# A Mamba and expert-routing kernel on one core: VectorE's work items of a step, set behind the next step's dBu products and ahead of its scans

## Chip, core and metric

The kernel runs on one core of a Trainium2 chip. The metric is the time of one execution on the device in microseconds (us), lower is better. TensorE is PE in the profile, VectorE is DVE, ScalarE is ACT, GpSimd is POOL, SyncE is SP.

## What is computed

Four sequences of 512 tokens with 128 features pass a Mamba block and then a layer of 8 experts of which each token uses one:

```
h  = layernorm(layernorm(x))
xz = in_proj(h);  u = silu(conv4(x part));  z = the other part
dt, Bm, Cm = x_proj(u);  dt = softplus(dt_proj(dt) + bias)
dA  = exp(dt[..., None] * A);  dBu = (dt * u)[..., None] * Bm      # 16 states for each of 256 channels
h_t = dA_t * h_(t-1) + dBu_t                                       # scan over 512 tokens
y   = (sum over states of h * Cm + u * D) * silu(z);  x1 = x + h_input + out_proj(y)
e   = argmax over 8 centroids;  out = x1 + gated(expert e of layernorm(x1))
```

## The kernel before, in words

**Steps.** The scan is cut into 64 steps, n = 16 b + s: sequence b (0 to 3) and state s (0 to 15). The 256 channels are two halves c of 128 partitions, the 512 tokens lie along the free axis. Each engine has its own instruction stream, written out by hand, and runs it strictly in order; semaphores tie the streams together.

**One step.** ScalarE makes dA by an exponential (`decay`, L964), two steps ahead. dBu comes to the PSUM banks in one of two ways. In a *plain* step TensorE spreads the row of Bm over 128 partitions into bank psB (`spread_B`, L618), and VectorE multiplies it with dt*u, once per half, into the two psX banks (`inject`, L1227). In a *token* step (`by_token`: s odd and from 3 on, from 5 on in the first sequence, not step 63) ScalarE weighs the transposed dt*u (`weigh`, L989), and TensorE transposes the result (`turn_dBu`, L650), half 0 into psB, half 1 into a psX bank. VectorE then has no product to make in that step. In both, VectorE runs the two scans (`scan`, L1238), GpSimd multiplies each with Cm (`read_out`, L1488), and TensorE adds the products up in psY, two steps later (`sum_state`, L657). So plain and token steps alternate, but for steps 0, 1 and 2 of a sequence, all plain.

**What TensorE does in a step n**, in this order: if step n+1 is a token step, its half 0 (waits for the dBu of step n, since psB must be free, and for ScalarE's weighing); the sum of step n-2; half 1 of the token step (waits for the first scan of step n, which frees the bank); else the spreading for step n+1 behind the sum, which after a token step waits for that step's first scan; then its items.

**Items.** A table (`FRONT`, `TAIL`, `agenda`) gives other work to steps: the front of the next sequence (`front_moments`, `front_norm`, `front_low`, `front_rounding` on VectorE; convolution, projections, softplus elsewhere) and the tail of the sequence before (`tail_x1` L1267 with its moments, `tail_norm` up to xe at L1284, `tail_choose` from L1291, `tail_rank`, `route` up to te, `tail_gate`, `tail_b2`), as well as the experts' tiles. `steps(n, have)` issues those items of step n that an engine has. An item often needs one of an earlier step on another engine: xe of step 24 is transposed by TensorE in step 25 (L706), copied by ScalarE in step 25 (L1002), ahead of the softplus activations of steps 25 and 26 (L934 to L945) and of the weighing for step 29 (L989, issued in step 27). In sequence 1's steps 16 to 31 VectorE's items stand at steps 22, 23, 24, 27, 29, 30 and 31; sequence 2's, 16 steps on, are the same with `route` added at step 45; in sequence 3 they stand at 48, 54, 56, 59, 61 (with a `route`) and 62.

**The place of the change.** VectorE's main loop of the kernel before issued for each n: the products if step n is plain, the two scans, `tail_yz` at s = 2, the items. Behind the 64 steps the last expert tiles run until step 140.

Of the kernel before, what the change touches and what calls it, by code (L numbers as in the profile page):

```python
# [29 lines left out]
def build(nc, x, ln_gamma, ln_beta, in_proj_w, conv_w, conv_b, x_proj_w, dt_proj_w, dt_proj_b, A_log, D,  # L30
          out_proj_w, centroids, ln_g, ln_b, w1, b1, w2, b2, out):
    B, L, DM = x.shape
    DI, NS = A_log.shape
# [18 lines left out]
    LAG = 2  # L52
# [22 lines left out]
    with ctx:  # L75
# [210 lines left out]
        LAST = 140  # L286
# [71 lines left out]
        for g in range(NG):  # L358
            done = turn_at[FIRST[g + 1] - 1] + 3
# [7 lines left out]
        def by_token(n):  # L367

            return (n % NS % 2 == 1 and n % NS >= (5 if n < NS else 3) and n < B * NS - 1)
# [3 lines left out]
        def turned_before(n):  # L373

            return sum(i < n for i in TURNED)

        def spread_before(n):

            return n - turned_before(n)
# [5 lines left out]
        def dBu_bank(n, c):  # L385

            if by_token(n):
                return psX[lead[n]] if c else psB
            return psX[lead[n] ^ c]

        def steps(n, have):

            for name, i in agenda[n]:
                if name in have:
                    have[name](i)
# [688 lines left out]
        def _(dve):  # L1084
# [125 lines left out]
            def front_dtu(b):  # L1210

                dve.wait_ge(S["dt_ok"], b + 1)
                dve.wait_ge(S["u_ok"], 2 * b + 2)
                dve.tensor_tensor(dtu[b % 2][:, :, :], dt[b % 2][:, :, :], u[:, :, :], ALU.mult)\
                   .then_inc(S["dtu_ok"], 1)

            def inject(n):
                b, s = divmod(n, NS)
                if s == 0:
                    dve.wait_ge(S["dtu_ok"], b + 1)  # L1220
                dve.wait_ge(S["Bb_mm"], spread_before(n) + 1)
                for c in range(NC):
                    if n:
                        dve.wait_ge(S["h_ok"], NC * (n - 1) + c + 1)
                    elif c == 0:
                        dve.wait_ge(S["bc_ok"], 1)
                    dve.tensor_tensor(dBu_bank(n, c)[:, :], dtu[b % 2][:, c, :], psB[:, :], ALU.mult).then_inc(S["dBu_ok"], 1)  # L1227

            def scan(n):
                if n >= AHEAD:  # L1230
                    dve.wait_ge(S["hC_ok"], NC * (n - AHEAD + 1))
                for c in range(NC):
                    if by_token(n):
                        dve.wait_ge(S["turned_mm"], NC * turned_before(n) + c + 1)
                    else:
                        dve.wait_ge(S["dBu_ok"], NC * spread_before(n) + c + 1)
                    dve.wait_ge(S["dA_ok"], NC * n + c + 1)
                    dve.tensor_tensor_scan(hs[n % AHEAD][:, c, :], dA[n % AHEAD][:, c, :], dBu_bank(n, c)[:, :], 0.0,  # L1238
                                           ALU.mult, ALU.add).then_inc(S["h_ok"], 1)

            def last_readout():

                n = B * NS - 1
                dve.wait_ge(S["h_ok"], NC * (n + 1))
                dve.wait_ge(S["sum_mm"], n - AHEAD + 1)
                dve.wait_ge(Cb_in[n // PAIR % RING], 16 * (n // PAIR // RING + 1))
                dve.tensor_tensor(hC[n % AHEAD][:, 1, :], hs[n % AHEAD][:, 1, :], Cb[n // PAIR % RING][:, n % PAIR, :],
                                  ALU.mult).then_inc(S["last_ok"], 1)

            def tail_yz(b):  # L1250
                dve.wait_ge(S["sum_mm"], (b + 1) * NS)
                dve.wait_ge(S["zs_ok"], 2 * b + 2)
                if b:
                    dve.wait_ge(S["yzT_mm"], 2 * b)
                for i in range(2):
                    t = dve.tensor_tensor(yz[:, 2 * i:2 * i + 2, :], psY[:, 2 * i:2 * i + 2, :],
                                          zs[b % 2][:, 2 * i:2 * i + 2, :], ALU.mult)
                t.then_inc(S["yz_ok"], 1)
# [106 lines left out]
            def finish(b):  # L1365

                dve.wait_ge(S["b2_ok"], b + 1)
                for j in range(TB):
# [5 lines left out]
            have = dict(tail_moments=tail_x1, tail_norm=tail_norm, tail_choose=tail_choose,  # L1374
                        tail_sigm=tail_gate, tail_place=tail_rank, route=route, tail_b2=tail_b2,
                        finish=finish, front_moments=front_moments, front_norm=front_norm, front_low=front_low,
                        front_rounding=front_rounding)
# [6 lines left out]
            front_rounding(0)  # L1384
            first_steps()
            front_dtu(0)
            for n in range(LAST + 1):
                if n < B * NS:
                    if not by_token(n):
                        inject(n)  # L1390
                    scan(n)
                if NS < n < B * NS and n % NS == LAG:
                    tail_yz(n // NS - 1)
                if n == B * NS:
                    last_readout()
                    tail_yz(B - 1)
                steps(n, have)


# [149 lines left out]
```

## Time and profile before

| | us |
|---|---|
| median of 3 runs | 436.55 |
| lowest, highest | 431.81, 436.68 |
| profiled execution, its own time | 435.48 |
| profiled execution, span of the profile | 433.5 |
| VectorE busy in the span | 301.0 (69%) |
| TensorE busy in the span | 310.6 (72%) |
| ScalarE busy | 284.8 (66%) |
| GpSimd busy | 225.0 (52%) |
| mean granted TensorE clock, share of full speed | 0.841 |

The span is the stretch from the first to the last recorded instruction; 2.0 us of the execution lie around it. Step 0 begins at 40 us, the last scan ends at 349.5 us, and the rest is the tail of sequence 3 and the expert tiles. A timeline row gives start, length, engine, line, operation, what is written and read, the count of merged instructions and, in brackets, the engine's idle time before it with what ended it. Times are those of the span.

### The profile page before, as it was taken

What the parts mean: (1) busy time and instruction counts of PE and PEld (TensorE: products, weight loads), DVE (VectorE), ACT (ScalarE), POOL (GpSimd) and SP (SyncE); (2) the same over time, 40 slices, a digit from 0 to 9 for tenths busy, and PEclk for the clock granted to TensorE, in tenths of its full rate; (3) what the DMA queues carried; (4) which work ended last, traced back from release to release, by engine and by line L of the source; (5) the groups of instructions that cost most, each with busy time, mean ns of one, the idle gap of its engine ahead of it and who ended that gap; (6) DMA issues with size and microseconds to landing.
All of it is one profiled execution on the core that took longest, in us unless ns stands there. A gap on an engine that the chain in (4) does not pass through costs nothing. (4 is left out here: it accounts for less than half of the span.)

```text
span 433.5 us, 6638 instructions
## 1 busy us (share of the span) xinstructions
PE 310.6 (72%) x1940; PEld 256.8 (59%) x1940; DVE 301.0 (69%) x577; ACT 284.8 (66%) x632; POOL 225.0 (52%) x200
## 2 busy tenths in 40 slices
PE   3871397895658978675897770859988888967970
PEld 2430384674555746564575570748978888866870
DVE  5237984767897899999789999886799853312001
ACT  3259656879946795984479595427999646744760
POOL 5000374385955657694565668886455730171303
PEclk9995689869869985685998657758999999999995
DMA  7954211031222202111120210173432155255632
GB/s 208 349 153 145 73 51 48 2 101 49 57 65 72 76 22 80 48 48 48 57 91 8 93 49 6 38 257 111 170 123 99 69 170 168 81 157 174 208 116 56
DMA packets 36562, 43.31 MB, mean 100 GB/s; under 512 B 3034, under 2 KB 26051, under 8 KB 36528
## 3 DMA queue, kind: packets, MB, share of 16 engines
q1 hardware_dynamic: 34528, 40.33, 28.5%
q0 software_dynamic: 1200, 2.30, 1.8%
q8 instruction: 17, 0.28, 0.3%
q10 hardware_dynamic: 800, 0.27, 0.2%
q14 instruction: 17, 0.14, 0.1%
HBM read 25.99 MB, written 7.08 MB: 76 GB/s over the span
## 5 line engine op out<-in xcount | busy, mean ns | idle before, releaser
L1488 POOL TENSOR_TENSOR hC_room<-hs_room,Cb 128x512 f32<-128x512 f32 x127 | 158.6, 1272 | 121.3 <-DVE hs_room L1238 111.6
L1238 DVE TENSOR_TENSOR_SCAN hs_room<-dA,psX 128x512 f32<-128x512 f32 x102 | 119.6, 1202 | 9.6 <-PE psX L650 9.2
L657 PE MATMUL psY<-ident,hC_room 128*128 128x128 f32 x512 | 84.3, 320 | 0.0
L657 PEld LDWEIGHTS psY<-ident,hC_room 128*128 128x128 f32 x512 | 74.2, 169 | 9.0 <-issue 7.6
L650 PE MATMUL psB<-ident,dBuT 128*128 128x128 f32 x104 | 21.5, 343 | 37.8 <-ACT dBuT L989 22.4
L989 ACT ACTIVATE dBuT<-dtuT,BT 128x256 f32<-128x256 f32 x104 | 44.2, 502 | 5.2 <-PE psX L650 5.2
L618 PE MATMUL psB<-parts,pick 96*128 96x512 bf16 x38 | 16.8, 443 | 39.9 <-DVE psX L1227 34.0
L964 ACT ACTIVATE dA<-room,Aneg 128x512 f32<-128x512 f32 x64 | 42.4, 714 | 2.7 <-DVE hs_room L1238 2.5
L964 ACT ACTIVATE dA<-dt,Aneg 128x512 f32<-128x512 f32 x64 | 42.8, 727 | 1.7 <-DVE hs_room L1238 1.6
L650 PEld LDWEIGHTS psB<-ident,dBuT 128*128 128x128 f32 x104 | 14.9, 173 | 46.0 <-ACT dBuT L989 28.5
L786 PE MATMUL psF<-w_raw,hh 128*128 x296 | 40.6, 281 | 1.3 <-ACT room L1050 0.6
L1037 ACT ACTIVATE hh<-psU,w1s 128x128 f32<-128x128 f32 x104 | 29.8, 378 | 14.4 <-PE psU L777 14.4
L786 PEld LDWEIGHTS psF<-w_raw,hh 128*128 128x128 f32 x296 | 36.6, 194 | 2.9 <-issue 2.4
L1370 DVE SCALAR_TENSOR_TENSOR base<-xe,gate,base 128x128 f32<-128x128 f32 x16 | 4.6, 347 | 44.1 <-DMA xe<-y_tiles,slot 44.1
L1238 DVE TENSOR_TENSOR_SCAN hs_room<-dA,psB 128x512 f32<-128x512 f32 x26 | 31.3, 1204 | 4.7 <-issue 3.1
L1499 POOL DMA_INDIRECT x_tiles<-xe,slot x16 | 15.6, 978 | 34.2 <-DVE slot L1346 28.9
L1028 ACT ACTIVATE xsT<-psF,w1s 128x128 f32<-128x128 f32 x37 | 17.5, 474 | 22.9 <-issue 11.5
L1227 DVE TENSOR_TENSOR psX<-room,psB 128x512 f32<-128x512 f32 x38 | 24.4, 686 | 10.1 <-PE psB L618 10.1
L1508 POOL DMA_INDIRECT xe<-y_tiles,slot x16 | 15.3, 954 | 30.9 <-DMA y_tiles<-hC_room 14.4
L1227 DVE TENSOR_TENSOR psX<-dtu,psB 128x512 f32<-128x512 f32 x38 | 24.3, 685 | 8.6 <-PE psB L618 8.4
L618 PEld LDWEIGHTS psB<-parts,pick 96*128 96x128 bf16 x38 | 3.9, 102 | 43.8 <-issue 42.3
L777 PE MATMUL psU<-xsT,w1s 128*128 128x128 f32 x208 | 28.3, 280 | 0.4 <-ACT xsT L1028 0.4
(248 smaller groups left out, 588.7 us busy)
## 6 DMA issues: line engine op xcount, KB each, us to landing
Cb<-c_rows SPq DMA_DIRECT2D x32, 512.0 KB, 3.7
w1s<-w_raw SPq DMA_DIRECT2D x37, 259.0 KB, 2.4
w_raw<-in_L_ffn_w_dram SPq DMA_DIRECT2D x16, 256.0 KB, 5.9
x_tiles<-xe SPq DMA_DIRECT2D x7, 256.0 KB, 4.2
room<-x_tiles SPq DMA_DIRECT2D x5, 256.0 KB, 3.4
y_tiles<-room SPq DMA_DIRECT2D x5, 256.0 KB, 3.1
xt<-in_L_attn_x_dram SPq DMA_DIRECT2D x4, 256.0 KB, 3.5
out_dram<-base SPq DMA_DIRECT2D x8, 128.0 KB, 1.9
```

The source lines that it names most:

```text
L618: pe.matmul(psB[:, :], pick[:, s:s + 1].broadcast_to([3 * BC, P]), parts[b % 2][:, :], start=True, stop=True).then_inc(S["Bb_mm"], 1)
L650: t = pe.transpose(dBu_bank(n, c)[:, j * P:(j + 1) * P], dBuT[:, j, c, :], ident[:, :])
L657: t = pe.matmul(psY[:, j, c * P:(c + 1) * P], src[:, c, j * P:(j + 1) * P], ident[:, :], start=first and j % 2 == 0 and c == 0, stop=True, ...
L777: t = pe.matmul(up_bank(m)[:, j * P:(j + 1) * P], w1s[m % STAGES][:, j * P:(j + 1) * P], xsT[m % 2][:, :], start=(j == 0), stop=(j == NF - ...
L786: t = pe.matmul(psF[1][:, P:P + DM], hh[m % 2][:, j, :], w2T[:, bass.ds(expert[m], 1), j, :], start=(j == 0), stop=(j == NF - 1))
L964: act.activation(dA[n % AHEAD][:, c, :], dt[b % 2][:, c, :], ACT.Exp, scale=Aneg[:, c, s:s + 1])\
L989: t = act.activation(dBuT[:, j, :, :], dtuT[:, :, j, :], ACT.Copy, scale=BT[b % 2][:, j, s:s + 1])
L1028: act.activation(xsT[m % 2][:, :], turn_bank(m)[:, 0:P], ACT.Identity, scale=w1s[m % STAGES][:, F + NF:F + NF + 1], bias=w1s[m % STAGES][: ...
L1037: act.activation(hh[m % 2][:, j, :], up_bank(m)[:, j * P:(j + 1) * P], ACT.Relu, bias=w1s[m % STAGES][:, F + j:F + j + 1]).then_inc(S["rel ...
L1227: dve.tensor_tensor(dBu_bank(n, c)[:, :], dtu[b % 2][:, c, :], psB[:, :], ALU.mult).then_inc(S["dBu_ok"], 1)
L1238: dve.tensor_tensor_scan(hs[n % AHEAD][:, c, :], dA[n % AHEAD][:, c, :], dBu_bank(n, c)[:, :], 0.0, ALU.mult, ALU.add).then_inc(S["h_ok"], 1)
L1488: pool.tensor_tensor(hC[n % AHEAD][:, c, :], hs[n % AHEAD][:, c, :], Cb[n // PAIR % RING][:, n % PAIR, :], ALU.mult).then_inc(S["hC_ok"], 1)
```

## The change

VectorE's stream alone is written in another order. A counter `done` tells up to which step its items are issued. They are issued only in plain steps, behind the two products and ahead of the two scans: those of all steps that are still due. So the items of a step before a plain one move behind that step's products; the items of a step before a token step wait for two scans more, and for the products of the plain step behind it. Those of steps 62 and 63 stand behind the last read-out. The tables and the streams of PE, ACT, POOL and SP are as they were.

```diff
+            done = 0
+            for n in range(B * NS):
+                if not by_token(n):
+                    inject(n)
+                    while done < n and n < B * NS - 1:
+                        steps(done, have)
+                        done += 1
+                scan(n)
+                if NS < n and n % NS == LAG:
                     tail_yz(n // NS - 1)
-                if n == B * NS:
-                    last_readout()
-                    tail_yz(B - 1)
+            last_readout()
+            for n in range(done, B * NS):
+                steps(n, have)
+            tail_yz(B - 1)
+            for n in range(B * NS, LAST + 1):
                 steps(n, have)
```

VectorE, steps 22 to 24 of the kernel before. Step 22 is plain, 23 a token step (its scans read psB and psX0); L1267 to L1142 are the items of step 22, L1176 to L1180 those of step 23, L1227 the products of step 24:

```order
L1267 TENSOR_TENSOR win_raw<-psF0,xres0 128x512
L1136 BN_STATS bst2<-win_raw 128x6 x4
L1139 BN_AGGR mv2<-bst2 128x2 x4
L1141 TENSOR_SCALAR vv2<-mv2 128x4
L1142 SCALAR_TENSOR_TENSOR vv2<-vv2,mv2 128x4
L1238 SCALAR_TENSOR_TENSOR hs_room<-dA2,psB 128x512
L1238 SCALAR_TENSOR_TENSOR hs_room<-dA2,psX0 128x512
L1176 COPY dtlow<-psF1 8x512
L1179 CAST parts0<-psF1 96x512
L1180 TENSOR_TENSOR room<-psF1,parts0 96x512
L1227 TENSOR_TENSOR psX1<-dtu1,psB 128x512
L1227 TENSOR_TENSOR psX0<-dtu1,psB 128x512
```

The same place in the changed kernel:

```order
L1238 SCALAR_TENSOR_TENSOR hs_room<-dA2,psB 128x512
L1238 SCALAR_TENSOR_TENSOR hs_room<-dA2,psX0 128x512
L1227 TENSOR_TENSOR psX1<-dtu1,psB 128x512
L1227 TENSOR_TENSOR psX0<-dtu1,psB 128x512
L1267 TENSOR_TENSOR win_raw<-psF0,xres0 128x512
L1136 BN_STATS bst2<-win_raw 128x6 x4
L1139 BN_AGGR mv2<-bst2 128x2 x4
L1141 TENSOR_SCALAR vv2<-mv2 128x4
L1142 SCALAR_TENSOR_TENSOR vv2<-vv2,mv2 128x4
L1176 COPY dtlow<-psF1 8x512
L1179 CAST parts0<-psF1 96x512
L1180 TENSOR_TENSOR room<-psF1,parts0 96x512
```

The scans of step 23 and the products of step 24 now stand ahead of both groups of items, and nothing stands between the scans of steps 22 and 23, or between the scans of step 23 and the products of step 24.

VectorE again, the end of the items of step 24 and what follows them, in the kernel before:

```order
L1280 TENSOR_TENSOR nr<-nr,vv2 128x4
L1284 TENSOR_SCALAR xe0<-win_raw,mv2,rs2 128x128 x4
L1238 SCALAR_TENSOR_TENSOR hs_room<-dA1,psB 128x512
L1238 SCALAR_TENSOR_TENSOR hs_room<-dA1,psX1 128x512
L1227 TENSOR_TENSOR psX0<-dtu1,psB 128x512
L1227 TENSOR_TENSOR psX1<-dtu1,psB 128x512
L1238 SCALAR_TENSOR_TENSOR hs_room<-dA2,psX0 128x512
```

And in the changed kernel:

```order
L1238 SCALAR_TENSOR_TENSOR hs_room<-dA1,psB 128x512
L1238 SCALAR_TENSOR_TENSOR hs_room<-dA1,psX1 128x512
L1227 TENSOR_TENSOR psX0<-dtu1,psB 128x512
L1227 TENSOR_TENSOR psX1<-dtu1,psB 128x512
L1147 TENSOR_TENSOR rs2<-yy2 128x8
```

then, behind the rest of the norm:

```order
L1280 TENSOR_TENSOR nr<-nr,vv2 128x4
L1284 TENSOR_SCALAR xe0<-win_raw,mv2,rs2 128x128 x4
L1238 SCALAR_TENSOR_TENSOR hs_room<-dA2,psX0 128x512
```

xe stood ahead of the scans of step 25; it now stands behind them and behind the products of step 26.

## Rows read from the trace of the kernel before

**Rows 1.** Windows: us, busy (x instructions) of each engine, PEclk, DMA share, GB/s.

```profile
198.00:274.00 76.00, 52.44 (x280) 41.70 (x281) 69.30 (x109) 49.65 (x90) 48.97 (x40) 0.75 0.15 49
274.00:345.00 71.00, 58.75 (x468) 54.65 (x467) 58.56 (x100) 52.48 (x139) 46.39 (x39) 0.89 0.38 130
```

**Rows 2.** Waits of VectorE from 40 to 350 us: total, times, longest.

```profile
DVE psX L1227 <- PE psB L618: 18.5, 9, 3.7
DVE hs_room L1238 <- PE psX L650: 9.2, 9, 3.5
```

**Rows 3.** Timeline of VectorE, scans of step 22 to scans of step 26.

```profile
147.40 2.32 DVE L1238 TENSOR_TENSOR_SCAN hs_room<-dA,psX 128x512 f32<-128x512 f32 x2
149.65 0.66 DVE L1267 TENSOR_TENSOR win_raw<-psF,xres 128x512 f32<-128x512 f32 x1
...
151.97 1.22 DVE L1238 TENSOR_TENSOR_SCAN hs_room<-dA,psB 128x512 f32<-128x512 f32 x1
...
154.35 0.70 DVE L1176 COPY dtlow<-psF 8x512 f32<-8x512 f32 x1
...
156.41 1.28 DVE L1227 TENSOR_TENSOR psX<-dtu,psB 128x512 f32<-128x512 f32 x2
157.60 2.32 DVE L1238 TENSOR_TENSOR_SCAN hs_room<-dA,psX 128x512 f32<-128x512 f32 x2
...
164.20 1.46 DVE L1284 TENSOR_SCALAR xe<-win_raw,mv,rs 128x128 f32<-128x128 f32 x4
...
167.82 1.26 DVE L1227 TENSOR_TENSOR psX<-dtu,psB 128x512 f32<-128x512 f32 x2
169.00 2.32 DVE L1238 TENSOR_TENSOR_SCAN hs_room<-dA,psX 128x512 f32<-128x512 f32 x2
```

**Rows 4.** Timeline of TensorE over the same steps.

```profile
150.69 0.60 PE L650 MATMUL psB<-ident,dBuT 128*128 128x128 f32 x4
...
152.00 0.60 PE L650 MATMUL psX<-ident,dBuT 128*128 128x128 f32 x4
...
155.02 0.38 PE L618 MATMUL psB<-parts,pick 96*128 96x512 bf16 x1
...
160.74 2.07 PE L607 MATMUL psU<-dtlow,dtwT 8*128 8x512 f32 x2
...
164.45 1.97 PE L657 MATMUL psY<-ident,hC_room 128*128 128x128 f32 x8
...
166.94 0.58 PE L618 MATMUL psB<-parts,pick 96*128 96x512 bf16 x1 [0.52 <-DVE hs_room L1238]
167.31 1.06 PE L706 MATMUL psF<-ident,xe 128*128 128x128 f32 x4
...
170.11 1.91 PE L657 MATMUL psY<-ident,hC_room 128*128 128x128 f32 x8
```

**Rows 5.** Timeline of ScalarE: copy of xe, end of softplus, weighing for step 29.

```profile
168.41 0.60 ACT L1002 ACTIVATE yzT<-psF 128x512 f32<-128x512 f32 x1 [5.37 <-PE psF L706]
...
175.03 1.06 ACT L945 ACTIVATE room<-room 128x1024 f32<-128x1024 f32 x1
...
177.22 1.69 ACT L989 ACTIVATE dBuT<-dtuT,BT 128x256 f32<-128x256 f32 x4
```

**Rows 6.** The tile rs: duration ns min/median/max, first and last start.

```profile
L1148 DVE TENSOR_TENSOR rs<-rs,vv x8: 166/1188/1198, 9.7 to 366.5; 128x8 f32<-128x8 f32 x8
```

**Rows 7.** Timeline of VectorE at four other places.

```profile
100.50 1.22 DVE L1196 SCALAR_TENSOR_TENSOR room<-room 128x1024 f32<-128x1024 f32 x1 [2.30 <-ACT room L945]
...
314.52 1.29 DVE L1227 TENSOR_TENSOR psX<-dtu,psB 128x512 f32<-128x512 f32 x2
...
342.19 1.29 DVE L1227 TENSOR_TENSOR psX<-dtu,psB 128x512 f32<-128x512 f32 x2
...
353.01 1.29 DVE L1256 TENSOR_TENSOR yz<-psY,zs 128x512 f32<-128x512 f32 x2 [2.08 <-PE psY L657]
```

**Rows 8.** Timeline of GpSimd, read-outs of steps 62 and 63.

```profile
346.63 3.73 POOL L1488 TENSOR_TENSOR hC_room<-hs_room,Cb 128x512 f32<-128x512 f32 x3
```

More of the change, by code:

```diff
@@ L1386, in _ @@
             front_dtu(0)
[L1387 to L1392, printed above, removed]
-                    tail_yz(n // NS - 1)
-                if n == B * NS:
-                    last_readout()
-                    tail_yz(B - 1)
+            done = 0
[7 more added lines that the diff above has]
+                if NS < n and n % NS == LAG:
+                    tail_yz(n // NS - 1)
+            last_readout()
[3 more added lines that the diff above has]
+            for n in range(B * NS, LAST + 1):
                 steps(n, have)
```

## Prediction, made before the changed kernel ran

> **What bounds the kernel now.** I read the windows first. In the third sequence's stretch VectorE is busy 69.3 of 76 us, in the fourth 58.6 of 71 with TensorE at 58.8 [rows 1]: VectorE's stream sets the pace, and TensorE is close behind. The waits of VectorE say what the rest is. In the scan loop its products wait 18.5 us for the spreading of Bm and its scans 9.2 us for transposed halves [rows 2], so the two engines hand work back and forth, and the question of this change is what VectorE does while TensorE is late. Then I read the timelines of both engines side by side over steps 22 to 26 [rows 3, 4], with ScalarE's [rows 5]. The reader is to see there that no wait stands in brackets in the rows of VectorE: the items are what lies between the scans while TensorE catches up. The scans of step 22 end near 149.65; half 0 of step 23 is turned only from 150.69 and half 1 from 152.00. The items of step 22, 149.65 to 151.97, cover that exactly. In the same way the items of step 23, 154.35 to 156.41, cover the spreading, which comes at 155.02, and those of step 24, from about 159.9 to 165.7, cover the slow run of L607 and the sum up to 166.4 and the spreading at 166.94.
>
> **What the change moves.** It adds and removes no instruction. Each group of items goes behind the products of the next plain step. What this gains is that TensorE gets psB back earlier, by the length of the items, so half 0 of the next token step is early. What it loses is the cover above: VectorE runs the two scans of a token step and the products behind it with nothing between, meets TensorE's backlog unprotected, and then pays the items in full before the next scan. And whoever waits for an item gets it later; on VectorE nothing stands behind an item but the scans, on TensorE and ScalarE everything does.
>
> **Term 1, steps 0 to 16: 0.** Few items. The rounding of step 11 waits for ScalarE until 100.50 in either order, with 2.30 us of idle before it [rows 7]. The products of step 12 (1.2 us) can now go into this wait: 1.2 gained. The moments and norm of steps 14 and 15 now follow each other without two scans between them, so ScalarE's root is waited for: some 1 us lost. I take 0, ends -1.2 and +1.0.
>
> **Term 2, steps 17 to 32: +4.** Step by step from rows 3 to 5.
> (a) Step 23's second scan starts when half 1 is turned, 152.6, and ends at 153.8. The products of step 24 wait for the spreading, 155.02 + 0.38, and end near 156.6, against 157.6 before. Then items of 2.3 + 2.1 us: the scans of step 24 start at 161.0 where they started at 157.60. That is +3.4.
> (b) Half 1 of step 25 needs the first of these scans (162.2), so it is turned by 162.9. L607 takes 160.74 to 164.45 = 3.7 us, the sum 1.97: spreading at 168.5, products at 168.9 to 170.1. The norm of step 24 lasts 5.8 us now; with the GpSimd waits of its small operations gone (1188 against 166 ns, [rows 6], three and some parts of one) I estimate 2.4. The scans of step 26 start at 172.5, before 169.00: +3.5.
> (c) xe is now ready at 172.5. TensorE issued its transposes at 167.31 without a wait; it will stand there, idle since 169, and behind them are queued half 0 and half 1 of step 27, the sum and the spreading for step 28. On ScalarE the copy of xe (168.41) has the softplus (until 176.1) and the weighing for step 29 (until 178.9) behind it, with no idle time listed [rows 5]. From the transposes to the end of the weighing are 178.9 - 167.3 = 11.6 us. So that weighing ends near 184.2, +5.3, and with it TensorE's halves of step 29 and VectorE's scans of step 29.
> (d) In steps 30 and 31 some is given back: small VectorE operations that now run beside GpSimd's read-out take 1.19 us where 0.17 is possible [rows 6], and there are three or four such in these steps. I take 1.3 back, leaving +4. The bounds: at full clock TensorE turns four blocks in 0.60 us (150.69) instead of the 1.06 of the row at 167.31, and if with it the ring of (c) closes in time the same walk ends at -1.4; with nothing given back it is +5.3.
>
> **Term 3, steps 33 to 48: +3.** The same items in the same places, on the same clock (0.75) [rows 1]. `route` in step 45 stands beside a GpSimd backlog in either order, since GpSimd's own softplus parts follow the rounding, which is as late as the scans. I take one less than in term 2, as the bounds here are +1 and +4.
>
> **Term 4, steps 49 to 63: +0.3.** TensorE works on expert tiles here without gaps. The products of step 56, at 314.52 [rows 7], come directly behind the spreading in both orders. The items of step 54 (2.3 us), which were free, move behind them: the scans of step 56 +2.4. But TensorE's queue goes on meanwhile, each later pair is shorter by what it is ahead, and the items of steps 56 to 61 are small: I get +1.3 at step 58, +0.8 at step 62 and, since the gate of step 62 leaves the way, +0.3 at the last scan. Bounds -0.5 and +2.4.
>
> **Term 5, behind the last scan: +1.7.** `route` of step 61 ended before the products of step 62 (342.19); it now begins behind them and ends near 344. GpSimd has four scatters of that result ahead of the read-outs of steps 62 and 63, which ran 346.63 to 350.36 [rows 8]. They move back by about 1.8 us, TensorE's last sums with them, and the yz of the last sequence (353.01, now waiting 2.08 us for these sums [rows 7]). From there to the end is one chain of tail, routing, scatter and tiles. Bounds 0 and +3.
>
> **Sum.** 0 + 4 + 3 + 0.3 + 1.7 = +9.0. On the profiled execution: span 433.5 + 9.0 = 442.5, with 2.0 around it 444.5. The median of the runs is 1.1 above the profiled execution's 435.48. What a measurement of this kernel can tell from no change is about 2%, 8.7 us.
>
> **The clock.** TensorE's granted clock is 0.75 in the third sequence's stretch and 0.89 in the fourth [rows 1]. The rows from 160.74 on are at the lower level, 1.2 GHz, behind idle stretches. The change adds idle time at (c) and cannot raise the clock there. This is why I take the slow durations.
>
> **A rule that speaks for the change.** L1148, 8 elements per partition, takes 166 ns at best and 1188 ns at the median [rows 6]. The Trainium skill, SBUF — State Buffer, section "Who interferes with whom", says that a VectorE instruction with two SBUF inputs contends with a GpSimd instruction that reads SBUF, and that one blocks fully until the other is done. The trace agrees. Behind scan, scan, product, GpSimd's read-out of the last half has mostly ended, so the items would run free of it.
>
> **Rivals.**
> (A) *Faster: VectorE is freed.* Mechanism: TensorE, given psB early, turns half 0 and adds up while VectorE does items beside an idle GpSimd, so every token step's scans find their halves ready. The waits for halves (9.2 us, of which some 5 hang on yz at steps 18, 34 and 50 and stay) give 4; a dozen small operations at 1.0 saved each [rows 6] give 12; the exposed spreading takes back some 10. That is -6: 429.5. It decides if xe late by some 3 us does not hold ScalarE. For it speaks the 1188 ns; against it the unbroken rows of ScalarE.
> (B) *Little: the ring closes.* TensorE at full clock works its backlog off inside the scans. By the lower walks: 0 - 1.4 + 1.0 + 0.3 + 1.7 = +1.6, with up to +4 for a partial miss; I take +2.5: 438.0.
> (C) *Much slower: each wait counts.* Nothing is given back in steps 30, 31, 46 and 47, the ring slips in every sequence, and the expert tiles come late too: 1 + 5.3 + 4 + 2.4 + 3 = +15.7: 451.2. For it speaks that the engines' queues are in order and every item's reader is late; against it that some readers have many steps of room.
> (D) The change does not do what it says: the counter issues every step's items once, in order, and the rows above show it; under 1 in 100.
>
> **How the numbers follow.** The forecast (+4 to +13) 0.50, (A) 0.11, (B) 0.22, (C) 0.17. The forecast lies on the 2% line: I give a little over half of it to slower. Slower by over 2%: 0.28 + 0.17 = 0.45. Faster by over 2% (under 427) is the far end of (A): 0.06. Within 2%: 0.49. The range reaches from 433, where most of (A) is left out, to 453, where the end of (C) is left out. The predicted time is 444.5.
>
> **What would show it right or wrong.** Right: a wait for TensorE of 1 to 2 us ahead of the products of steps 24, 40 and 56; L706 waiting for xe for some 3 us in steps 25 and 41; the weighing for steps 29 and 45 later by some 5 us against step 17 and step 33; L1148 mostly near 0.17 us; GpSimd's scatters of the second group later by 2 us against the scans. Wrong: no wait at L706, or ScalarE idle ahead of the weighing of step 29; then (A) or (B) holds. If the last scan is late by less than 3 us but the end by more, only term 5 was right.

## The result, and the profile after

| | before | after |
|---|---|---|
| median of the runs, us | 434.18 (4 runs) | 448.86 (4 runs) |
| lowest, highest | 430.96, 436.68 | 447.65, 450.29 |
| profiled execution, us | 435.48 | 447.98 |
| its span, us | 433.5 | 446.2 |
| VectorE busy, us | 301.0 | 284.6 |
| TensorE busy, us | 310.6 | 312.6 |
| GpSimd busy, us | 225.0 | 224.6 |
| mean granted TensorE clock | 0.841 | 0.836 |

The changed kernel takes 1.0344 times as long, 95% interval 1.0248 to 1.044. That is slower, by more than the 2% a measurement can tell. The forecast was 444.5 in a range of 433 to 453. The span grew by 12.7 us where I had +9.0, and the medians are 14.7 us apart. The profiled executions of two experiments, e6 and e7, were slow ones of their kernels; all ratios leave slow runs out.

The head of the profile's page, after:

```profile
span 446.2 us, 6639 instructions
...
PE 312.6 (70%) x1940; PEld 255.6 (57%) x1940; DVE 284.6 (64%) x577; ACT 285.9 (64%) x632; POOL 224.6 (50%) x200
```

The first lesson stands here: VectorE, the engine that set the pace, does the same 577 instructions in 16.4 us less, and the kernel is 12.7 us slower. The tile rs shows how the busy time fell (columns as in [rows 6]):

```profile
L1148 DVE TENSOR_TENSOR rs<-rs,vv x8: 167/168/173, 9.8 to 378.5; 128x8 f32<-128x8 f32 x8
```

The median of this small operation was 1188 ns in [rows 6] and is 168 ns now. Lines of GpSimd's stream are numbered five higher in the changed kernel: its L1493 is L1488 of the kernel before. The waits of the changed kernel, from 40 to 365 us, show what took the place of that time (engine, line, what is waited for: total us, times, longest):

```profile
DVE psX L1227 <- PE psB L618: 42.2, 26, 3.9
...
DVE hs_room L1238 <- PE psX L650: 12.7, 10, 2.9
...
DVE hs_room L1238 <- POOL hC_room L1493: 6.2, 5, 1.8
...
PE psF L706 <- DVE xe L1284: 10.3, 3, 4.6
```

Against [rows 2] the products wait 23.7 us more for the spreading (18.5 to 42.2), in 26 places in place of 9. The scans' wait for halves rose by 3.5 us. The last row was no row of the kernel before: TensorE now stands at L706 until xe is there, once in each of three sequences.

VectorE's timeline over steps 22 to 26 and on to the second scan of step 29, after; its pieces answer to [rows 3]:

```profile
145.00 2.33 DVE L1238 TENSOR_TENSOR_SCAN hs_room<-dA,psX 128x512 f32<-128x512 f32 x2
148.98 1.22 DVE L1238 TENSOR_TENSOR_SCAN hs_room<-dA,psB 128x512 f32<-128x512 f32 x1 [1.65 <-POOL hC_room L1493]
...
153.04 1.29 DVE L1227 TENSOR_TENSOR psX<-dtu,psB 128x512 f32<-128x512 f32 x2 [1.59 <-PE psB L618]
154.24 0.69 DVE L1267 TENSOR_TENSOR win_raw<-psF,xres 128x512 f32<-128x512 f32 x1
...
158.75 2.32 DVE L1238 TENSOR_TENSOR_SCAN hs_room<-dA,psX 128x512 f32<-128x512 f32 x2
...
167.19 1.29 DVE L1227 TENSOR_TENSOR psX<-dtu,psB 128x512 f32<-128x512 f32 x2 [3.91 <-PE psB L618]
...
169.74 1.11 DVE L1284 TENSOR_SCALAR xe<-win_raw,mv,rs 128x128 f32<-128x128 f32 x4
170.77 2.32 DVE L1238 TENSOR_TENSOR_SCAN hs_room<-dA,psX 128x512 f32<-128x512 f32 x2
...
186.33 1.22 DVE L1238 TENSOR_TENSOR_SCAN hs_room<-dA,psX 128x512 f32<-128x512 f32 x1 [1.28 <-PE psX L650]
```

In [rows 3] no wait stands in brackets. Here three stand within 19 us (1.65, 1.59 and 3.91 us), and the items (154.24 to 158.83, and 168.40 to 170.85) begin only when the wait is over. The first of the three shows how a name in brackets is to be taken. It says GpSimd, but TensorE tells which one was late (timeline of TensorE, after, against [rows 4]):

```profile
148.28 0.60 PE L650 MATMUL psB<-ident,dBuT 128*128 128x128 f32 x4
149.59 0.60 PE L650 MATMUL psX<-ident,dBuT 128*128 128x128 f32 x4
152.62 0.38 PE L618 MATMUL psB<-parts,pick 96*128 96x512 bf16 x1
...
160.01 1.12 PE L650 MATMUL psX<-ident,dBuT 128*128 128x128 f32 x4 [2.19 <-DVE hs_room L1238]
...
166.52 0.63 PE L618 MATMUL psB<-parts,pick 96*128 96x512 bf16 x1
170.91 1.12 PE L706 MATMUL psF<-ident,xe 128*128 128x128 f32 x4 [3.75 <-DVE xe L1284]
...
182.62 1.12 PE L650 MATMUL psB<-ident,dBuT 128*128 128x128 f32 x4 [5.96 <-ACT dBuT L989]
```

and GpSimd, after:

```profile
146.39 2.49 POOL L1493 TENSOR_TENSOR hC_room<-hs_room,Cb 128x512 f32<-128x512 f32 x2 [2.18 <-DVE hs_room L1238]
```

Half 0 of step 23 ends at 148.28 + 0.60 = 148.88, and the scan that reads it starts at 148.98. GpSimd's two read-outs of step 22 end at the same 148.88, but the scan of step 23 needs only those up to step 20 (three buffers, `AHEAD`), and they ended by 144.20. It waited for the half, as the items of step 22 had done in its place in the kernel before. L706 ran at 167.31 without a wait in [rows 4] and runs at 170.91 now, behind 3.75 us of standing. ScalarE passes this on (timeline of ScalarE, after; the same three places as [rows 5]):

```profile
172.06 0.60 ACT L1002 ACTIVATE yzT<-psF 128x512 f32<-128x512 f32 x1 [8.04 <-PE psF L706]
...
178.69 1.06 ACT L945 ACTIVATE room<-room 128x1024 f32<-128x1024 f32 x1
...
180.87 1.69 ACT L989 ACTIVATE dBuT<-dtuT,BT 128x256 f32<-128x256 f32 x4
```

All three moved by the same amount, 3.65 or 3.66 us (168.41 to 172.06, 175.03 to 178.69, 177.22 to 180.87): a queue in order carries one late item to everything behind it.

**Where the 12.7 us came from.** The start of scans in both traces, in us of each span:

| scans of step | before | after | later by | of it in this stretch | forecast (bounds) |
|---|---|---|---|---|---|
| 0 | 41.32 | 40.03 | -1.3 | -1.3 (ahead of the loop, same order in both) | none |
| 16 | 123.41 | 121.01 | -2.4 | -1.1 | term 1: 0 (-1.2 to +1.0) |
| 32 | 198.87 | 202.66 | +3.8 | +6.2 | term 2: +4 (-1.4 to +5.3) |
| 48 | 278.83 | 289.21 | +10.4 | +6.6 | term 3: +3 (+1 to +4) |
| 63 | 347.17 | 358.10 | +10.9 | +0.5 | term 4: +0.3 (-0.5 to +2.4) |
| end of the span | 433.5 | 446.2 | +12.7 | +1.8 | term 5: +1.7 (0 to +3) |

The -1.3 ahead of the loop is no work of the change: e4, whose order is that of the changed kernel, begins its scans 0.05 us ahead of the kernel before. Counted from step 0 the span is 14.0 us longer, near the 14.7 of the medians.

### The profile page after: what moved, and what is told of

Read it like the earlier page. It is cut to its first block and busy times, and to the rows that moved or that the text cites. A ratio compares the mean times of both kernels' runs of the same rounds, so it can differ in the third digit from the quotient of the medians.

```text
span 446.2 us, 6639 instructions
## 1 busy us (share of the span) xinstructions
PE 312.6 (70%) x1940; PEld 255.6 (57%) x1940; DVE 284.6 (64%) x577; ACT 285.9 (64%) x632; POOL 224.6 (50%) x200
## 5 line engine op out<-in xcount | busy, mean ns | idle before, releaser
L1493 POOL TENSOR_TENSOR hC_room<-hs_room,Cb 128x512 f32<-128x512 f32 x127 | 158.2, 1271 | 129.8 <-DVE hs_room L1238 122.6
L1238 DVE TENSOR_TENSOR_SCAN hs_room<-dA,psX 128x512 f32<-128x512 f32 x102 | 119.8, 1206 | 13.8 <-PE psX L650 12.7
L650 PE MATMUL psB<-ident,dBuT 128*128 128x128 f32 x104 | 20.1, 326 | 31.3 <-ACT dBuT L989 30.7
L1227 DVE TENSOR_TENSOR psX<-dtu,psB 128x512 f32<-128x512 f32 x38 | 24.4, 689 | 21.2 <-PE psB L618 21.2
L1227 DVE TENSOR_TENSOR psX<-room,psB 128x512 f32<-128x512 f32 x38 | 24.4, 689 | 21.0 <-PE psB L618 20.9
L650 PEld LDWEIGHTS psB<-ident,dBuT 128*128 128x128 f32 x104 | 14.7, 168 | 38.6 <-ACT dBuT L989 33.8
L618 PE MATMUL psB<-parts,pick 96*128 96x512 bf16 x38 | 16.4, 430 | 26.2 <-DVE psX L1227 25.6
L1028 ACT ACTIVATE xsT<-psF,w1s 128x128 f32<-128x128 f32 x37 | 17.6, 475 | 23.2 <-issue 10.6
L650 PE MATMUL psX<-ident,dBuT 128*128 128x128 f32 x104 | 19.8, 324 | 12.6 <-DVE hs_room L1238 12.6
```

Of the source, the lines that this page charges most:

```text
L650: t = pe.transpose(dBu_bank(n, c)[:, j * P:(j + 1) * P], dBuT[:, j, c, :], ident[:, :])
L1493: pool.tensor_tensor(hC[n % AHEAD][:, c, :], hs[n % AHEAD][:, c, :], Cb[n // PAIR % RING][:, n % PAIR, :], ALU.mult).then_inc(S["hC_ok"], 1)
```

## The experiments

Twelve kernels, in four groups. The edits of e1, e3, e4 and e5 are against the changed kernel, the others against the kernel before. Theory 1 is the prediction's walk: VectorE, put behind TensorE without its items as cover, waits for the spreading, and the late xe stops TensorE and, through ScalarE, the weighing. Its rival says that either the order against the products or the wait for the spreading alone does it. Offsets in the profiles are the start of a step's products against the kernel before, both counted from the products of step 0.

### Which half of the change costs: e1, e2

e1 leaves the items of a step ahead of a *token* step between the scans, where they were, and moves only those ahead of a plain step behind the products:

```diff
                 scan(n)
...
+                if by_token(n + 1):
+                    steps(n, have)
+                    done = n + 1
```

> One half of the change: the items of a step before a token step stay where they were, between the two steps' scans (22, 24, 38, 40, 54, 56 among them); only the items of a step before a plain one move behind that step's products. Theory 1 (cover lost and late items): the cover of the two token halves and xe's time stay; only the items of 7, 11, 15, 23, 27, 29, 31 and so on are exposed behind the spreading. From the trace before: products of step 24 at 155.5 instead of 156.4, items 23 behind them, scans of step 24 some 1 us later; 1 to 1.5 us per sequence, 3 to 4 us in all over the kernel before, ratio 1.007 to 1.010, and L706 waits for xe for under 1 us. Rival (the spreading wait alone makes the loss): nearly all of the change's loss, +10 us or more.

e2 does the other half: items pass a token step's scans, but stay ahead of the products.

```diff
+            done = 0
...
-                steps(n, have)
+                while done <= n and not by_token(n + 1):
+                    steps(done, have)
+                    done += 1
```

> The other half: all items stay ahead of the products, but those of a step before a token step move behind that token step's scans (22 to 23, 24 to 25). Theory 1: token scans meet turned halves late (1.65 us of wait in step 23), the norm of step 24 comes late by two scans, the spreading stays covered: +1.8 us at the scans of step 24, +1.2 to 2 at those of step 26, then some of the ring over xe: 2 to 4 us per sequence, 6 to 9 in all, ratio 1.014 to 1.021. Rival (the spreading wait alone): about as the kernel before, under +2 us.

Measured: e1 1.0014 (0.9968 to 1.0059), e2 1.0176 (1.0065 to 1.0288). e1 costs nothing that can be measured, where theory 1 expected 3 to 4 us (1.007 to 1.010): a miss. Its products wait often:

```profile
DVE psX L1227 <- PE psB L618: 30.1, 21, 3.7
```

That is 30.1 us in 21 places against 18.5 in 9, with no loss of time. So the wait for the spreading is not by itself the price: the items behind it run in 7.6 us less (busy 293.4 against 301.0). The rival falls; the loss sits in passing the token step's scans. In e2's trace all of it has come by step 40 (offset +4.1 at step 32, +7.4 at step 40, +7.0 at the last yz): the first two sequences pay, and the last, which theory 1 expected to pay 2 to 4 us as well, does not.

### Which items: e5, e6, e9

The two largest groups that pass a token step's scans are the moments (steps 22, 38, 54) and the norm up to xe (24, 40, 56). e5 is the changed kernel with the moments back in place:

```diff
                 scan(n)
...
+                if n in (22, 38, 54):
+                    steps(n, have)
+                    done = n + 1
```

> The changed kernel, but the items of steps 22, 38 and 54 (the moments) go back between the scans of 22 and 23, 38 and 39, 54 and 55. Theory 1 (the items between two steps' scans cover TensorE while it turns the halves, so 2.3 us of items are free there): the products of step 24 start where the changed kernel starts them (PE sets them), and its scans 2.3 us earlier; the norm then is earlier too, but still waits for the spreading. In each of the three places some 2 to 2.5 us less, 5 to 7 us under the changed kernel in all, ratio 1.014 to 1.020. Rival (only the late norm, through xe, costs): under 2 us less, ratio 1.027 or more.

e6 is the kernel before with nothing but the moments moved:

```diff
+            done = 0
...
-                steps(n, have)
+                while done <= n and n not in (22, 38, 54):
+                    steps(done, have)
+                    done += 1
```

> The kernel before, with one part of the change: only the moments of steps 22, 38 and 54 move past the scans of steps 23, 39 and 55; they stay ahead of the products, and nothing else moves. Theory 1: the scans of step 23 wait 1.6 us for the turned halves and the items then run in full, products of step 24 later by 1.8 us (as e2 showed there: 2.32 against 0.48 at step 22), the norm stays ahead of the scans of step 25, so no ring: 1.8 to 2 us in each place, 4 to 6 us in all, ratio 1.009 to 1.014, and no growth from step 24 to 32. Rival (the place of the moments is free, what costs in e2 is the norm): under 1 us, ratio 1.00.

e9 is the kernel before with nothing but the norm moved, past the scans of steps 25, 41, 57 and behind the products of 26, 42, 58:

```diff
+            done = 0
...
                     inject(n)
+                        while done < n:
+                            steps(done, have)
+                            done += 1
...
-                steps(n, have)
+                if n not in (24, 25, 40, 41, 56, 57):
+                    steps(n, have)
+                    done = n + 1
```

> The kernel before, with one part of the change alone: the norms of steps 24, 40 and 56, which make xe, move behind the scans of steps 25, 41, 57 and behind the products of 26, 42, 58, as the change has them; the moments and all else stay. Theory 1, sharpened by e3, e5 and e6: two losses add, each paid where its items lie. Here the spreading for step 26 (166.94 in the trace before) comes behind L607 and the sum with nothing on VectorE between, so the products wait 2 to 4 us; the norm runs in 2.4 us instead of 5.8 beside an idle GpSimd; xe is late by 1 to 3 us, L706 waits, the weighing for step 29 is late. In all 3 to 7 us over the kernel before, ratio 1.007 to 1.016, with L706 waiting for xe in all three sequences. Rival (only the moments' place costs): ratio under 1.004.

Measured: e5 1.0159 (1.0109 to 1.0209), e6 1.0086 (1.0041 to 1.0131), e9 1.0166 (1.0115 to 1.0217). Both groups cost, the norm about twice as much as the moments, and together they make 0.9 + 1.7 = 2.6 of the 3.4 points. Taking the moments out of the whole change gives back 3.44 - 1.59 = 1.85 points. By the middle values that is more than the 0.86 they cost alone; the intervals are too wide to show that the two add to each other. e6's ratio lies just under what I expected (1.009 to 1.014), e9's just above (1.007 to 1.016), e5's inside (1.014 to 1.020). Of e6's trace only the place of the change is read: the products of step 24 are 1.8 us late there, as expected, and have no wait before them, because the moments now cover the spreading after the scan had waited uncovered.

e9 shows steps (b) and (c) of the prediction by themselves. VectorE, e9:

```profile
163.13 1.29 DVE L1227 TENSOR_TENSOR psX<-dtu,psB 128x512 f32<-128x512 f32 x2 [4.82 <-PE psB L618]
...
166.70 2.32 DVE L1238 TENSOR_TENSOR_SCAN hs_room<-dA,psX 128x512 f32<-128x512 f32 x2
```

and TensorE, e9:

```profile
166.84 1.12 PE L706 MATMUL psF<-ident,xe 128*128 128x128 f32 x4 [3.75 <-DVE xe L1284]
...
178.55 1.11 PE L650 MATMUL psB<-ident,dBuT 128*128 128x128 f32 x4 [5.03 <-ACT dBuT L989]
```

The products of step 26 wait 4.82 us, L706 waits 3.75 us, and the next weighing is waited for 5.03 us where it was 3.99 before. With no moments moved, the picture at L706 is that of the changed kernel. L706 stands in all three sequences of e9, 11.4 us in sum.

### Is it the reader of xe: e3, e4, e7

e3 is the changed kernel with the norm back directly behind its scans; e4 is the changed kernel with the *reader* of xe on TensorE and ScalarE one step later, in the table; e7 makes e4's edit in the kernel before, as a control.

```diff
+                if n in (24, 40, 56):
+                    steps(n, have)
+                    done = n + 1
```

```diff
-                ("tail_norm", 5), ("tail_xeT", 6),
+                ("tail_norm", 5), ("tail_xeT", 7),
```

> The changed kernel, but the norms of steps 24, 40 and 56, which make xe, go back to directly behind their step's scans. Theory 1 (the late xe holds TensorE, then ScalarE's softplus, then the weighing for steps 29 and 45): L706 no longer waits (3.75 us now), the weighing for step 29 ends 2 to 3 us earlier against step 24's scans; the small operations wait for GpSimd again. About 2 to 2.5 us less per sequence: 5 to 6 us under the changed kernel, ratio to the kernel before 1.018 to 1.022. Rival (xe is all of it): 10 us or more under the changed kernel, about the kernel before. Rival (xe costs nothing): the changed kernel's ratio, 1.03.

> The changed kernel with the reader of xe one step later (the transposes L706 on TensorE and the copy on ScalarE in steps 26, 42 and 58), so that TensorE does not stand at xe ahead of the halves of step 27, and ScalarE's softplus of step 25 is ahead of the copy. Theory 1: no wait at L706, the weighing for step 29 some 3 us earlier against step 24's scans, 3 to 6 us under the changed kernel in all, ratio 1.018 to 1.024. Rival (late xe costs nothing): as the changed kernel, 1.03 or more.

> Control for e4: the kernel before, with the reader of xe (TensorE's transposes, ScalarE's copy) one step later. If e4 gained because a late xe no longer holds two queues (theory 1), nothing is to be had here, as xe is in time: within 1.5 us of the kernel before, ratio 0.997 to 1.004. Rival (the later place is better by itself, whatever VectorE does): 4 us under the kernel before, as in e4, ratio 0.99.

Measured: e4 1.0247 (1.0162 to 1.0331), 3.8 us less than the changed kernel by the medians and 4.7 by the spans, where I expected 3 to 6 (the ratio is just above the expected 1.018 to 1.024). The four runs of each kernel do not overlap (443.46 to 445.38 against 447.65 to 450.29), though the intervals of the two ratios do. e7 1.0006 (0.9964 to 1.0049): the same edit gives nothing where xe is in time. Its ten runs spread widely (433.53 to 443.53 us), but no reading of them makes it 4 us faster than the kernel before. Of e4's 4.7 us by the spans 1.7 fall in steps 34 to 36, where the loss does not come from the order (see term 3 below). So the standing at L706 costs some 3 to 4 us of the 12.7, and only because xe is late. In e4's TensorE the transposes run without a wait, behind both halves of step 27:

```profile
172.92 0.68 PE L650 MATMUL psX<-ident,dBuT 128*128 128x128 f32 x4 [0.60 <-DVE hs_room L1238]
173.43 0.60 PE L706 MATMUL psF<-ident,xe 128*128 128x128 f32 x4
```

The row of waits for it (10.3 us in the changed kernel) is gone, while the products wait even longer for the spreading:

```profile
DVE psX L1227 <- PE psB L618: 47.4, 25, 3.9
```

This, with e1, separates the two waits: 42 or 47 us at the products say nothing of the price, while taking away 10 us at L706 gives 3 to 4 us back. Nor is the total at L706 a price by itself: it is 13.4 us in e5 and 11.4 in e9, more than the changed kernel's 10.3, and both lose half as much.

e3 came to 1.0266 (1.0127 to 1.0406), where I expected 1.018 to 1.022. Its interval holds both that and the changed kernel, so it decides nothing by its time. Its trace has no wait at L706 either and is 3.0 us ahead of the changed kernel at step 38 and 4.0 us at step 54, but only 2.5 us at the last yz; 1.7 us of the lead lie in steps 34 to 36 (term 3 below), and what it loses in the last sequence I did not find.

### Where the half that costs nothing gains: e8, e10, e11, e12

Since e1 costs nothing overall, and its profile is 3.6 us ahead at step 22, I moved items behind the products (never past a token step's scans) only where e1's profile gained: in steps 0 to 15 and 40 to 52.

```diff
+            done = 0
...
                     inject(n)
+                        while done < n:
+                            steps(done, have)
+                            done += 1
...
-                steps(n, have)
+                if by_token(n + 1) or not (n < NS or 40 <= n < 53):
+                    steps(n, have)
+                    done = n + 1
```

> The kernel before, with items moved behind the next plain step's products only where e1 gained: items of a step before a plain one, in steps 0 to 15 and 40 to 52. Nothing moves past a token step's scans. By e1's checkpoints (3.6 us ahead at step 20, 1.9 lost between 22 and 38, 0.6 gained between 38 and 54): 3.5 to 4.5 us under the kernel before, ratio 0.990 to 0.993. Rival (e1's lead was the state of the clock in one profile and not the order): ratio 0.997 to 1.003.

e10 has only the first stretch, with `n >= NS` as the condition, e11 only the second, `not 40 <= n < 53`; e12 is e8 again, beside e11.

> e8 without its part in steps 40 to 52: items of a step before a plain one move behind its products in steps 0 to 15 only. If e8's gain is where its checkpoints put it (5.4 us ahead at step 20, of which I hold 3.6 for the order and the rest for the clock; 1.6 more behind step 40): 3 to 5 us under the kernel before, ratio 0.989 to 0.993. If the gain lies in steps 40 to 52: ratio over 0.997.

> The kernel before, with the items of steps ahead of a plain step behind that step's products in steps 40 to 52 alone. In the kernel that had both stretches changed (ratio 0.9861), the profile gained 5.4 us up to step 22 and only 1.6 us between steps 38 and 54, while the same order of steps 0 to 15 gained 2.2 us in the kernel that had it alone (ratio 0.9955). Theory 1 (the gain of this stretch is what the profile shows, 1.6 us; the 3 us that the two early parts differ by is the spread between executions): ratio 0.994 to 0.998. Rival (the two parts add up, 0.9861 less 0.9955): ratio 0.988 to 0.993.

> The kernel with both stretches (steps 0 to 15 and 40 to 52) once more, beside the one with the second alone. Theory 1 (it was partly spread): ratio 0.988 to 0.994 this time. Rival (its gain is all its own): 0.982 to 0.988 again, with some 5 us gained up to step 22 in its profile.

| | ratio | 95% interval | median, us | before beside it |
|---|---|---|---|---|
| e8, both stretches | 0.9861 | 0.9814 to 0.9907 | 429.58 | 435.84 |
| e12, both again | 0.9877 | 0.9818 to 0.9935 | 429.54 | 434.87 |
| e10, first alone | 0.9955 | 0.992 to 0.999 | 431.78 | 434.48 |
| e11, second alone | 1.0013 | 0.9976 to 1.005 | 436.11 | 434.87 |

Both stretches together are faster than both kernels: 1.4% and 1.2% below the kernel before in two separate measurements. Both intervals lie below 1, but the gain is under the 2% that counts as faster here. The profile's head of e8 stands at

```profile
span 425.9 us, 6638 instructions
...
PE 314.4 (74%) x1940; PEld 258.9 (61%) x1940; DVE 295.5 (69%) x577; ACT 285.0 (67%) x632; POOL 224.7 (53%) x200
```

with VectorE busy 5.5 us less than before and the span 7.6 us shorter; this time the freed time was not given to waits (21.5 us at the products against 18.5). e8 itself gained more than expected (1.4 points against 0.7 to 1.0). What expectations I had of the parts missed: 0.5 points for the first (expected 0.7 to 1.1) and nothing to be measured for the second (expected 0.2 to 0.6 by theory 1, 0.7 to 1.2 by its rival). In the profiles the second stretch is worth 1.5 us in e11 (offset from +1.95 at step 38 to +0.48 at step 54), 1.6 in e8 and 1.1 in e12. But e10, which has the order of the kernel before in this stretch, gains 1.0 us there too: 1.4 us of the offset between steps 50 and 52, where the kernel before took long in its one profile (term 4 below), less 0.4 lost ahead of them. So the second stretch is worth half a microsecond at most by these profiles, which agrees with e11's time. The first is worth 2.2, 5.4 and 3.6 us up to step 22 in three kernels whose order is the same until there, and five profiles with the order of the kernel before differ by more than that (last section). Even at their face value of 2.2 + 1.5 = 3.7 us the parts make less than the 5.3 to 6.3 us between the medians. e12's ratio lies at the edge between what theory 1 and its rival expected, and its 3.6 us up to step 22 between theirs. That the whole is more than its parts is shown by the times (0.9861 and 0.9877 against 0.9955 and 1.0013); why stays open.

## Why the prediction held where it did, and where it failed

**What bounds the kernel.** Right in its core: no wait in brackets in [rows 3] because the items covered TensorE's backlog. With the items gone, waits of 1.65, 1.59 and 3.91 us stand there.

**Term 1.** Sized 0, measured -1.1, near its lower bound of -1.2. Both pieces that it named came: between the scans of steps 10 and 12 the offset falls by 1.2 us, as the wait of the rounding shrinks from 2.30 us ([rows 7]) to 0.21, and from there to step 16 it rises by 1.3. What it left out is step 2, and the small operations are the reason. e10 shows them: in step 2 the scans start 1.17 us earlier, counted from step 0, and L1148 takes 0.17 us there in place of 1.19. All eight kernels with this order have 1.17 to 1.19 us at step 2. The sum over steps 4 to 16 is less sure than that, since profiles of one order differ there by several us (last section).

**(a), the scans of step 24.** Forecast +3.4, measured against step 22: 157.60 - 147.40 = 10.20 before, 158.75 - 145.00 = 13.75 after, so +3.55. Right.

**(b), the scans of step 26.** With four scans of 1.1 us behind the 161.0 of (a), the products at 168.9 were to wait 3.4 us; they wait 3.91. The norm was to take 2.4 us in place of 5.8; it takes 170.77 - 168.40 = 2.4. The scans of step 26 are +4.2 against step 22 where I had +3.5. Right in kind; the size is 0.7 short. Most of this is TensorE at the lower clock level (1.2 GHz; the granted clock was 0.50 from 160.00 to 167.20): half 1 of step 25 took 1.12 us where I gave it 0.7, and the spreading 0.63 where I took the 0.38 of 155.02.

**(c), the ring.** L706 stands 3.75 us for xe, "some 3 us" forecast; ScalarE has the copy, the softplus and the weighing behind it. The end of that weighing moves from 177.22 + 1.69 = 178.91 to 180.87 + 1.69 = 182.56, and with the 2.4 us by which step 22 was early that is +6.1 where I had +5.3. e9 has the same wait with the norm alone moved; e4 takes it away and gets 3 to 4 us back, e7 gets none. This link is shown; that a ring of this length costs its full length in each sequence is not, as e5 and e9 have the wait three times and lose 1.6 and 1.7 points.

**(d), what is given back.** Here term 2 failed in size. I took 1.3 us back in steps 30 and 31; it was 0.5: +6.7 at the scans of step 30 (185.66 to 190.00 less the -2.4), +6.2 at those of step 32. Term 2 so came to +6.2, above its upper bound of +5.3. The bound had held the ring's own +5.3 with nothing given back, and the ring was 0.8 longer.

**Term 3.** This is the step that failed by most: +6.6 where I had +3 and a bound of +4. I had taken "one less than in term 2" and had no row for it. The same walk came again in full: the scans of step 40 lose +3.55 us against step 38, the very number of step 24, and 1.7 us more had been lost between the scans of steps 32 and 38 (+1.66). This last part lies between the scans of steps 34 and 36 and is not the work of the order. The windows over exactly these two steps, first before, then after, then e3 and e1 (us, busy (x instructions) of PE, PEld, DVE, ACT and POOL, PEclk, DMA share, GB/s):

```profile
206.74:216.75 10.01, 8.46 (x47) 5.67 (x47) 7.05 (x9) 4.12 (x9) 5.50 (x5) 0.98 0.22 62
```

```profile
210.53:222.21 11.68, 9.79 (x46) 7.09 (x45) 7.05 (x9) 4.02 (x9) 5.47 (x5) 0.82 0.20 55
```

```profile
209.20:219.21 10.01, 7.27 (x45) 5.30 (x45) 7.05 (x9) 4.02 (x9) 5.47 (x5) 1.00 0.20 68
```

```profile
203.54:215.22 11.68, 9.12 (x45) 7.10 (x45) 7.05 (x10) 4.02 (x9) 5.47 (x5) 0.83 0.18 54
```

e3, e4 and e5 have the order of the changed kernel here and take the 10.01 or 10.02 us of the kernel before. e1, which loses nothing over the whole, takes 11.68, and e7, whose VectorE runs the order of the kernel before, 12.85. VectorE and ScalarE are busy for nearly the same time in all fourteen traces (7.05 to 7.07 and 4.01 to 4.13 us); what differs is TensorE's clock. The nine traces with 10.0 us have a granted clock of 0.85 to 1.00 in these steps, the three with 11.4 to 11.7 us 0.82 to 0.85, and the two with 12.8 and 12.9 us 0.73. So 1.7 of the 6.6 us go with the clock of one execution; why it was low there stays open. The other 4.9 us are still above the bound of +4.

**Term 4.** +0.5 against +0.3, and this is luck. Counted from step 54, the scans of step 56 are +2.35 and those of step 58 +1.4 later, as the walk had it (+2.4 and +1.3). But then nothing more is given back: +2.25 at step 62 and +1.9 at the last scan, where I had +0.8 and +0.3. The sum came out only because 1.4 us are gained between the scans of steps 50 and 52, for which the walk had no row. The kernel before needed 12.04 us for these two steps in its profile; e10, with the same order of VectorE there, needed 10.61 (windows as above):

```profile
286.70:298.74 12.04, 9.20 (x49) 8.44 (x50) 7.04 (x9) 4.08 (x10) 7.21 (x6) 0.61 0.69 238
```

```profile
283.71:294.32 10.61, 7.75 (x49) 7.00 (x50) 7.06 (x10) 4.09 (x10) 6.81 (x6) 0.70 0.71 257
```

The three traces with 12.0 to 12.2 us have a granted clock of 0.60 or 0.61 in these steps, the other eleven (10.6 to 11.5 us) 0.66 to 0.93. So the step of this term that failed is "TensorE's queue goes on meanwhile, each later pair is shorter by what it is ahead".

**Term 5.** +1.8 against +1.7: right. The products of step 56 have the wait that was named (term 4), and the yz moves as it should:

```profile
323.55 1.29 DVE L1227 TENSOR_TENSOR psX<-dtu,psB 128x512 f32<-128x512 f32 x2 [1.76 <-PE psB L618]
...
358.10 2.32 DVE L1238 TENSOR_TENSOR_SCAN hs_room<-dA,psX 128x512 f32<-128x512 f32 x2
...
365.24 1.29 DVE L1256 TENSOR_TENSOR yz<-psY,zs 128x512 f32<-128x512 f32 x2 [1.59 <-PE psY L657]
```

GpSimd's scatters of the second group, first before, then after:

```profile
341.82 1.01 POOL L1499 DMA_INDIRECT x_tiles<-xe,slot  x1 [1.81 <-DVE slot L1346]
```

```profile
354.27 1.01 POOL L1504 DMA_INDIRECT x_tiles<-xe,slot  x1 [3.13 <-DVE slot L1346]
```

They move by 12.45 us, the scans of step 63 by 10.93: 1.5 us later against the scans, 1.8 forecast. The yz behind them (353.01 in [rows 7]) moves by 12.23.

**The rivals.** (A) had its mechanism confirmed and its sign wrong: 16.4 us of busy time were saved where it had 12, and 27.2 us of waiting for the spreading and the halves came in its place (23.7 + 3.5). That is nearly the 29.1 us of saved time and lost time together (16.4 + 12.7). (A) hung on "if xe late by some 3 us does not hold ScalarE"; it was late, and it did hold it. (B), a ring that closes, fell at the 3.65 us that ScalarE carried on unchanged. (C), +15.7, said that each wait counts and that nothing is given back. Of its terms the second and third came true and more, the first, fourth and fifth did not (-1.1, +0.5 and +1.8 against 1, 2.4 and 3). The time lies between the forecast and (C), nearer to (C): 448.86 against 444.5 and 451.2. So the direction, the places and the chain of (a) to (c) were right. The sum was 3.7 us short by the spans, and errors of both signs are in it: terms 2 and 3 were 5.8 too small, term 1 and the start of the loop 2.4 too large, terms 4 and 5 0.3 too small.

**Busy time and the span.** VectorE's busy time fell by 5% and the span rose by 3% (284.6 and 446.2 above). The Trainium skill, Perfetto Trace Analysis, section "Identifying the Most-Contended Engine", says to optimize the engine of highest occupancy first, and the section "Optimization Strategy" behind it to find the gaps on that engine and what they wait for. Read by busy time alone the change should have gained up to 16.4 us. The trace agrees with the second step, which decided here: the gaps grew by more than the busy time fell.

## What to carry to other kernels

Work that seems to stand in the way between two dependent instructions may be the cover of another engine's backlog: before moving it, put the engines' timelines side by side and ask what comes when it is gone. Follow each late result into the queues of its readers and sum what is behind it there; a wait that is already hidden (42 us at the products) can be free, while 10 us in the middle of an in-order queue are not. If the walk of one sequence has been worked out and the next has the same items in the same places, take the same number again rather than a smaller one. And before a loss in one stretch of a profile is put down to the order, look whether kernels with the same order there have it too.

## What the runs showed of the hardware that I had not expected

- Small VectorE operations shrink when no read-out of GpSimd's runs beside them: L1148 on 128x8 elements 168 ns at the median in place of 1188, and VectorE's whole busy time 301.0 to 284.6 us by order alone. In e8, with the items moved in part, the median is 680 ns and the busy time 295.5. In the kernel before all five L1148 of 1186 to 1198 ns start 0.1 us after a read-out does and end 0.02 us after it, as at step 24:

```profile
160.21 1.27 POOL L1488 TENSOR_TENSOR hC_room<-hs_room,Cb 128x512 f32<-128x512 f32 x1
```

```profile
160.31 1.19 DVE L1148 TENSOR_TENSOR rs<-rs,vv 128x8 f32<-128x8 f32 x1
```

  The three of 166 to 172 ns have no read-out beside them; one of them runs beside GpSimd copies.
- Executions of one order part early and then run in step. The order of e8, e10 and e12 is the same until step 39; the offsets against the kernel before are -5.44, -2.18 and -3.57 us at step 22, and -5.44, -2.18 and -3.56 at step 38. e6, e7, e9 and e11 have the order of the kernel before up to step 22 and stand at -0.23, -1.73, -3.68 and +1.98 there. The clock differs in the stretch where e11 parts, 0.87 before and 0.81 in e11 from 124 to 142 us. So five profiles of one order lie up to 5.7 us apart at step 22, and a difference of this size between two single profiles tells nothing of the order.
